# Attention gathers: the wait for the preceding group's landing, counted and issued in two halves

## What was changed

`gathered[slot]` now counts the first four gathers of a group, and a new semaphore `gathered_late[slot]` the last four. SP waits for both before it reports the group. POOL no longer waits for the whole preceding group ahead of the first gather; it waits for the preceding group's first half ahead of gather 0, and for its second half ahead of gather 4. The relation stage passes no halves and stays as it was, without such a wait. Seven semaphores are added.

```diff
+HALF_G = G // 2
@@ report_groups (SP)
-            sp.wait_ge(gathered[g % R], 16 * G * (g // R + 1))
+            if late is None:
+                sp.wait_ge(gathered[g % R], 16 * G * (g // R + 1))
+            else:
+                sp.wait_ge(gathered[g % R], 16 * HALF_G * (g // R + 1))
+                sp.wait_ge(late[g % R], 16 * HALF_G * (g // R + 1))
             sp.sem_inc(ready, 1)
@@ gather_groups (POOL)
             if g >= R:
                 p.wait_ge(room, g - R + 1)
-            if landed and g >= 1:
-                p.wait_ge(gathered[(g - 1) % R], 16 * G * ((g - 1) // R + 1))
             p.sem_inc(go, 1)
             for j in range(G):
+                if halves is not None and g >= 1 and j % HALF_G == 0:
+                    half = j // HALF_G
+                    p.wait_ge(halves[half][(g - 1) % R], 16 * HALF_G * ((g - 1) // R + 1))
                 p.indirect_dma_start(ring[:, (g % R) * G + j, :], None, table,
                                      bass.IndirectOffsetOnAxis(ap=rows[:, g * G + j:g * G + j + 1], axis=0)
-                                     ).then_inc(gathered[g % R], 16)
+                                     ).then_inc((halves[j // HALF_G] if halves is not None else gathered)[g % R], 16)
@@ attend
+        gathered_late = [sem(f"gathered_late{s}") for s in range(R)]
-            report_groups(nc, z, block, k, gathered, ready, room, messages, BASE - 1, flags, flagged)
-            gather_groups(nc, z, block, k, k.h_dram, k.src_at, ring, gathered, room, go, landed=True)
+            report_groups(nc, z, block, k, gathered, ready, room, messages, BASE - 1, flags, flagged, gathered_late)
+            gather_groups(nc, z, block, k, k.h_dram, k.src_at, ring, gathered, room, go, halves=(gathered, gathered_late))
```

More of the change, by code:

```diff
@@ L810, in _, with report_groups @@
                     add(b)
-def report_groups(nc, z, block, k, gathered, ready, room, freed, start, flags=None, flagged=None):
+def report_groups(nc, z, block, k, gathered, ready, room, freed, start, flags=None, flagged=None, late=None):
     @block.sync
@@ L840, in _, with gather_groups @@
                     flags_of(past // G + 2)
-def gather_groups(nc, z, block, k, table, rows, ring, gathered, room, go, landed=False):
+def gather_groups(nc, z, block, k, table, rows, ring, gathered, room, go, halves=None):
     @block.gpsimd
```

## What the kernel has to compute

```python
h = (x @ W).reshape(n, HEADS, OUT_C)
a1 = jnp.sum(h * attn_l, axis=-1); a2 = jnp.sum(h * attn_r, axis=-1)
e = jax.nn.leaky_relu(a1[src] + a2[dst], negative_slope=0.2)
ex = jnp.exp(e - segment_max(e, dst)[dst])
alpha = ex / segment_sum(ex, dst)[dst]
out = segment_sum(h[src] * alpha[:, :, None], dst)
```

## Where the time went without the edit

| | us |
|---|---|
| median of 3 runs (lowest to highest) | 7264.18 (7263.37 to 7266.3) |
| span of the profiled execution, first to last instruction | 7273.9 |
| POOL busy | 3732.2 (51%) |
| DVE busy | 4196.6 (58%) |
| PE busy, weight loads | 5182.2 (71%), 3643.3 (50%) |
| ACT busy | 1495.1 (21%) |
| attention loop: first gather, last gather, last messages start | 426.28, 2970.0, 3022.36 |

### Its profile

The page is one execution under the profiler, slowest core; times in us unless marked ns, Lnnn a source line. Parts: engine busy times, 40 slices in busy tenths (PEclk is TensorE's granted clock), DMA queues, the critical chain, the costliest instruction groups (busy, mean ns, idle before and its releaser), DMA issues. The chain is left out here.

```text
span 7273.9 us, 102556 instructions
## 1 busy us (share of the span) xinstructions
PE 5182.2 (71%) x25352; PEld 3643.3 (50%) x25607; DVE 4196.6 (58%) x9436; ACT 1495.1 (21%) x2795; POOL 3732.2 (51%) x3885
## 2 busy tenths in 40 slices
PE   6856666666666666449958999777777777665495
PEld 4435545454545454336635444465555555554363
DVE  4337777777777777733446000377777776766433
ACT  1212222222222222224422333100000000000131
POOL 3446666666666666231233000477777777775324
PEclk8978888888888888759979999888888888887598
DMA  4523333333333333322321444333333333333244
GB/s 147 171 76 90 90 90 90 91 90 91 90 90 90 91 90 91 83 102 92 100 84 68 164 160 165 129 109 108 108 108 109 108 108 109 106 105 99 82 127 141
DMA packets 360152, 770.67 MB, mean 106 GB/s; under 512 B 91010, under 2 KB 225056, under 8 KB 346720
## 3 DMA queue, kind: packets, MB, share of 16 engines
q0 software_dynamic: 174720, 490.64, 23.9%
q1 hardware_dynamic: 178256, 272.40, 10.9%
q10 hardware_dynamic: 7056, 6.43, 0.3%
HBM read 575.54 MB, written 208.31 MB: 108 GB/s over the span
## 5 line engine op out<-in xcount | busy, mean ns | idle before, releaser
L855 POOL DMA_INDIRECT rg_ring<-y_dram,src_at x1624 | 1550.7, 955 | 1195.5 <-POOLq L933 700.9
L855 POOL DMA_INDIRECT ga_ring<-h_dram,src_at x1624 | 1560.8, 961 | 995.2 <-issue 920.6
L1640 PE MATMUL rg_psS<-rg_ring,rg_hot_w 128*128 x4032 | 1162.3, 452 | 412.7 <-SPq L832 315.2
L1066 PE MATMUL ga_psS<-ga_msg,ga_hot 128*128 128x280 f32 x4032 | 1332.6, 496 | 18.3 <-DVE ga_msg L1203 12.9
L1640 PEld LDWEIGHTS rg_psS<-rg_ring,rg_hot_w 128*128 128x128 f32 x4032 | 912.7, 231 | 658.5 <-issue 492.9
L1066 PEld LDWEIGHTS ga_psS<-ga_msg,ga_hot 128*128 128x128 f32 x4032 | 966.3, 247 | 312.6 <-DVE ga_msg L1203 32.1
L1753 DVE TENSOR_SCALAR rg_hot_t<-rg_psB,pair_node,place 128x1024 bf16<-128x1024 f32 x255 | 341.2, 1338 | 615.7 <-PE rg_psB L942 615.7
L1449 PE MATMUL rr_psY<-rr_wr,rr_xt 128*128 128x512 f32 x1568 | 676.1, 594 | 2.5 <-DMA rr_xt<-x_dram 2.5
L1203 DVE SCALAR_TENSOR_TENSOR ga_msg<-ga_psW,ga_ring 128x2112 f32<-128x2112 f32 x253 | 591.7, 2339 | 0.0
L1104 PE MATMUL ga_psI<-ident,ga_sta 128*64 128x128 f32 x257 | 90.4, 352 | 688.7 <-ACT ga_sta L1041 688.6
L1449 PEld LDWEIGHTS rr_psY<-rr_wr,rr_xt 128*128 128x128 f32 x1568 | 298.7, 191 | 377.9 <-issue 374.6
(11 more groups left out here) (336 smaller groups left out, 7357.1 us busy)
## 6 DMA issues: line engine op xcount, KB each, us to landing
y_dram<-rr_big SPq DMA_DIRECT2D x98, 1024.0 KB, 3.8
f_x<-xg_dram SPq DMA_DIRECT2D x224, 128.0 KB, 2.1
yg_dram<-f_y SPq DMA_DIRECT2D x224, 128.0 KB, 1.7
ga_ring<-h_dram,src_at POOLq DMA_INDIRECT x1624
rg_ring<-y_dram,src_at POOLq DMA_INDIRECT x1624
xg_dram<-x SPq DMA_DIRECT2D x2, 6272.0 KB, 35.1
f_w<-L_ffn_W SPq DMA_DIRECT2D x16, 512.0 KB
h_dram<-op_row SPq DMA_DIRECT2D x49, 136.0 KB
```

The source lines that it names most:

```text
L855: p.indirect_dma_start(ring[:, (g % R) * G + j, :], None, table, bass.IndirectOffsetOnAxis(ap=rows[:, g * G + j:g * G + j + 1], axis=0)).t ...
L1066: o = pe.matmul(psS[:, u % 2, 0:MROW], hot[:, u, j, :], msg[:, u % 2, j, :], start=j == 0, stop=j == G - 1)
L1640: o = pe.matmul(psS[:, u % 2, 0:C], hot_w[:, u % 2, j, :], rows[:, j, :], start=j == 0, stop=j == G - 1)
```

## A guess before measuring

POOL's gathers, stalled at each group for a landing, were taken to bound the attention loop. 467 (stall) + 21 (late gathers) - 0 (added waits) - 8 (last step) = 480 us off 7264.2 gave 6784 us, range 6755 to 6880.

## Timing with the edit

Run time went down by 6.7%.

| | before | after |
|---|---|---|
| median of the runs taken together (us) | 7265.03 (7263.37 to 7266.3, 4 runs) | 6782.11 (6780.9 to 6784.65, 4 runs) |
| ratio | | 0.9335, 95% interval 0.9322 to 0.9348 |
| span of the profiled execution | 7273.9 | 6782.8 |
| attention: first gather to last group's first | 2534.85 | 2046.50 |
| attention: last gather to last messages' start | 52.4 | 52.5 |

The changed kernel takes 483 us less in the runs, 491 us less between the two profiled executions. 488 of these 491 us lie in the gathers of the attention; what comes behind it has its length of before within 3 us (the relation stage's gathers run over 2044 us before and 2042 us after). 6784 us had been forecast.

What follows compares the result with a forecast made beforehand.

Steps and rivals of the forecast that it cites:

- What bounds the kernel: Attention loop: POOL sets the pace, eight gathers and then a stall for a landing; the slot wait never holds.
- Part 1: Attention group boundaries: the stall for the whole group's landing goes, 3.57 to 1.26 us at 202 boundaries, gain 467 us.
- Part 2: Attention gathers: the second gather, 1.0 us late in 21 groups, is late no more; gain 21 us.
- Part 3: Added waits of POOL and SP cost 0 us; rival at 53 us, with late gathers staying, chance 0.07.
- the 0.26 us: Part of the old gap neither landing (2.03) nor usual 0.30; upper bound for a wait's price, 53 us in all.
- Part 4: Attention compute: steps need 7.86 us against 8.16 offered, so compute keeps up; no slot holds POOL; 8 us allowed.
- The 8 us allowed for a last step: Attention's end: compute stands one step further behind the last landing than before, 8 us off the gain.
- PE's clock: Attention steps: low clock follows PE's idle time, so it costs only time that would be waited anyway.
- The low-clock rival: Attention: PE stays at the low clock, 8.78 us a step, gain 324 us, 6940 us; chance 0.05.
- The 156 us less: Attention: gain lost if PE, waiting for DMA each pass, falls to half clock each time; 324 in place of 480.
- The stall as a wait's price: Rival: any POOL wait on a DMA's semaphore costs 2.31 us, met or not; 467 us more, 7731 us; chance 0.03.
- GpSimd and DVE keeping each other out: Rival: DVE instructions with two SBUF inputs wait for gathers, 2.9 us more a step, 7435 us; chance 0.02.

Runs made afterwards that it cites:

- e1: Kernel before with POOL's landing wait in the attention removed and nothing in its place: 6783.0 us, ratio 0.9335.
- e3: Kernel before with its wait for the whole preceding group moved ahead of gather 1 (6911.2 us) or, in a second kernel, ahead of gather 2 (6782.6 us).
- e6: Changed kernel with the old wait for the whole preceding group put into the relation stage: 7265.6 us, ratio 0.9997 to the kernel before.
- e9: Changed kernel with a ring of 5 groups in place of 7, in the relation stage too: 8043.0 us, ratio 1.1071.
- e2: Changed kernel with the half's wait repeated ahead of every gather, 8 waits a group in place of 2: 6782.0 us, ratio 0.9331.
- e4: Changed kernel with both halves' waits put ahead of gather 0, so only the counting is split: 7263.5 us, ratio 0.9993.
- e10: Kernel before without POOL's per-group semaphore count that nobody waits for, in both gather stages: 7256.8 us, ratio 0.9986.
- e11: Kernel of e3 at gather 1, with POOL's per-group count moved to between that wait and gather 1: 7027.4 us, ratio 0.9672.
- e5: Changed kernel with only the first four gathers of each group from the eighth group on (attention values wrong): 6751.4 us, ratio 0.9290.
- e8: Changed kernel with a ring of 6 groups in place of 7: 6790.3 us, ratio 0.9349.

## Looking back

### Why the prediction was right, point by point

**What bounds the kernel.** POOL's gathers did. e1, e3, e6 and e9 move nothing but when POOL may start, and the time follows to within 10 us once the gap has been read from the profile.

**Part 1, 467 us for the stall.** The boundary fell from 3.57 to 1.26 us in all groups but one. The new waits are met in time, as the relation stage's time to landing had said: ACT's start after a group's last gather is 2.05 us in the changed kernel's median, 2.07 before, so gathers of the next group in flight don't slow a landing. e3 at gather 2 shows that the margin was larger than needed.

**Part 2, 21 us for the late gathers.** They went: second gathers make up 20.4 us of the gain. The whole is 202 x (12.549 - 10.131) = 488 us measured against 467 + 21 forecast, and that it agrees to the microsecond is luck. First gathers bring 463 us and not 467, as one of them waits 5.3 us for a slot, and 5 us come from the other six gathers of a group, of which nothing had been expected.

**Part 3, added waits at 0.** Right, by e2 and e4. But the 0.26 us that the prediction could not place in the old gap, and kept as a bound for a wait's price, was sized wrongly and named wrongly. POOL starts with almost no delay behind a landing when nothing stands beside the wait (2.1 us against ACT's 2.05), and the usual 0.30 us does not come on top; what stood in the gap was 0.4 to 0.5 us for a further instruction beside the held wait (e3, e10, e11). For the change itself it made no difference, since the whole gap went. It made the expectation for e3 at gather 1 wrong by 99 us, 202 x 0.49.

**Part 4, what is late next.** A step's need of 7.86 us against 8.16 offered held: e5 gives 7.94 over the loop's middle. The lag of the slow first steps was there and lasted for 71 steps (70 forecast). But slots held POOL up once, for 5.3 us over the usual distance, where none had been forecast with seven slots. That is a miss, and a small one; it went into the time, since gathers set the pace again at the end. e8 shows the same: its gathers take 9.3 us longer, its last messages follow the last gather by 52.4 us as in the other kernels with all gathers, and the kernel takes 8 us longer. The 8 us allowed for a last step were not needed (52.4 and 52.5 us from last gather to last messages); in the profiled executions this is the difference between 480 and 488. The runs moved by 483.

**PE's clock.** In the changed kernel it is 0.90 over 700 to 2400 us (0.82 before) and 0.93 in e5. It still falls to the half clock for parts of the loop (16 us of the changed kernel, granted clock third from the right):

```profile
1000.00:1004.00 4.00, 2.85 (x18) 1.00 0.38 104
1004.00:1008.00 4.00, 3.52 (x26) 0.78 0.42 111
1008.00:1012.00 4.00, 3.72 (x19) 0.80 0.44 113
1012.00:1016.00 4.00, 2.96 (x29) 1.00 0.40 114
```

This fall has no wait for a landing ahead of it: from 700 to 1059 us ACT waits for no report and PE for nothing longer than 0.9 us. e5 is alike: ACT never waits for SP from 700 to 2400 us, no wait of PE is over 0.9 us, and the clock is 0.57 from 1004 to 1008 us. So the prediction's sentence that a low clock follows PE's idle time and spares a compute side that lags fits the long waits (with most of them gone the clock rose from 0.82 to 0.90) and not the rest; what makes the clock fall there was not found. It did the forecast no harm: the 7.86 us steps on which it rests have a clock of 0.95 in them (2990 to 3022 us of the kernel before), those of the changed kernel take 7.90 us at 0.93 (700 to 1050 us), and e5's 7.94 at 0.93. The low-clock rival, 8.78 us for every step, fell.

The rule of the Trainium skill that a PE waiting for DMA in each pass goes cold in each pass (TensorE: Matmul & The Clock Gate, "HAM oscillation — how this bites in real kernels") could not be tested on the changed loop, which waits for a landing in only 68 of its 210 steps. The 156 us less that the prediction worked out with it did not come.

**The other rivals.** The stall as a wait's price: e2 excludes it, six more waits a group for nothing. GpSimd and DVE keeping each other out: POOL is busy for 39% of the time in e5 and for 76% in the changed kernel, and steps that wait for no gather take 7.94 and 7.90 us. The instruction that the prediction named takes 309 ns in the median in both. The longest of its 253 in the changed kernel takes 373 ns, 64 more than the median, so none was held up for half a gather (480 ns) while it ran:

```profile
L1183 DVE SCALAR_TENSOR_TENSOR ga_bent<-ga_both x253: 307/309/373, 474.4 to 2531.5; 128x144 f32<-128x144 f32 x127
L1184 DVE SCALAR_TENSOR_TENSOR ga_bent<-ga_both x253: 307/309/310, 469.5 to 2491.7; 128x144 f32<-128x144 f32 x127
```

The first line is of the changed kernel, the second of e5. The rule of the Trainium skill (SBUF — State Buffer, "Who interferes with whom") is about a DVE instruction with two SBUF inputs and a GpSimd one that reads SBUF; no blocking of a gather's length is seen here at either share.

### What to carry to other kernels

When one engine issues transfers one after another, look at its idle time at the borders of its batches: a gap of constant length in front of each batch, while a reader on another engine starts within the same gap, is a wait for landing, and it costs its full length per batch if all others wait for that engine in the end. It is enough to let the wait stand as many issues later as cover the time to landing (here two of 1.26 us for 2.1); more waits that are met cost nothing here (e2). Then check that a small ring doesn't bring the same wait back through slot release, and measure how far the next engine is (here 0.5%) before speeding up the issue further.

### What the runs showed of the hardware that was not expected

- A gather held by a wait starts 2.1 us after the preceding gather's end if that wait is all that stands between the two, and 2.6 us if another wait, even a met one, or a semaphore count stands there too (e10, groups below and from 7 on; e3 and e11, 0.86 and 1.36 us of idle time). Where no wait holds, more waits cost nothing (e2).
- In every eighth or ninth group the second gather comes late, by 0.8 to 1.3 us and by 1.75 on average in e11, when POOL has stood still ahead of the group's first or second gather; with five slots (e9) in every tenth group, and in every eleventh of the relation stage. Without a stall no second gather comes so late. The cause was not found.
- PE's granted clock fell below 1.00 again and again with no wait of PE over 0.9 us (e5, 0.93 over 700 to 2400 us; changed kernel, 0.93 over 700 to 1050 us). The cause was not found.
